# Two narrow products of a fused attention, mixture-of-experts and scan kernel, run over all 128 rows

## The chip, the cores and the metric

One core of a Trainium2 chip runs the kernel. The metric is the device time of one execution in microseconds; the median of three runs is given.

## The reference, cut to what matters

The input x has 8 batches of 512 tokens of 128 features. It passes through four layers, each added to its input after a layer norm:

```python
x = x + attention(layernorm(x))          # xpos rotation, softmax, decay mask
x = x + ffn(layernorm(x))                # 64 routed experts (8 chosen), 2 shared
x = x + scan(layernorm(x))               # 32 states, 512 steps of tanh
x = x + ffn(layernorm(x))                # the same weights again
```

The parts that matter here are the offsets of two layers:

```python
# ffn: for each expert e with gate weight cw[e] (zero where not chosen)
h   = silu(xf @ w1[e] + b1[e]) @ w2[e] + b2[e]
acc = acc + cw[e][:, None] * h
# scan: the outputs of a token
y = states @ C_w.T + C_b + x @ D_w.T + D_b
```

So the ffn's output holds the sum over the experts of the gate times b2[e], a product of the 64 gates of each token with a 64x128 matrix, and the scan's output holds C_b + D_b for every token.

## The kernel before, in words

Activations lie in SBUF for the whole run (tile `res`, tokens on partitions). First all eight batches go through attention. Then the two ffn layers are worked off as 16 chunks of 512 tokens (`JOBS`: seven chunks of the first layer, then alternately one of the second and one of the first), with the scan between them: its 512 steps run on VectorE (L807, `step`) and ScalarE (L659), each step needing the one before.

A chunk has 20 hidden blocks of 128 features (4 of the shared experts, 16 of the routed ones), and one block is one slot of the kernel's order. In a slot TensorE makes the first product of block n (`first_product`, three products L1021 to L1023 of high and low parts in the fast format float32r, with 512 columns each), and four slots behind it the second product (`second_product`), which adds the block to the chunk's output in PSUM. Between the two, ScalarE applies SiLU (L643), VectorE multiplies with the gate (L783), ScalarE makes the high part (L653) and GpSimd (L577) or VectorE (L793) the low part, for 12 or 7 of the 20 blocks; the other blocks use one full-precision product (L1005), which TensorE issues as two instructions.

All engines walk through the same slots (`slots`), and within a slot each engine issues its main work, its late work and then the stages that are due there (`slot`, tables `ATTEND`, `PREPARE`, `FINISH`, `SCAN_IN`, `SCAN_OUT`). Each engine's queue is in that order, and semaphores do the rest. A stage that matters here is `finish`: at slot 7 of the next chunk VectorE adds the chunk's transposed output to `res` (L817), and it waits for TensorE's transposes (L919) there.

Two groups of products are narrower than the rest.

- The experts' offsets b2. Gates and offsets are split in a high and a low part. `b2hl` holds the high part in partitions 0 to 63 and the low part in 64 to 127; `gate_hi` holds the gates' high part twice, in both halves; `gate_lo` holds the gates' low part on 64 partitions. At block `B2_AT` = 10 of each chunk's second product, L991 multiplies all 128 rows of `b2hl` with `gate_hi`, and L992 the first 64 rows of `b2hl` with `gate_lo`. GpSimd makes both parts of the gates (L565, L567). L996 is the next product, of the block's high part, whose weights are another tile.
- The scan's offsets C_b and D_b. They lie in partitions 0 and 1 of a tile of 34 partitions (`cd`, high part in `cdhl`) and once more in partitions 32 and 33 (`CD_LOW`), where the low part is made; the partitions between hold zeros. L1058 multiplies a tile of ones with `cdhl`, 34 rows and 512 columns, as the first product of the scan's output (stage `direct`, once for each of the 8 chunks); eight instructions L1060 (four full-precision products with 128 columns) follow it, and the states' product L1065 comes a slot later.

GpSimd's memsets (L499 to L503) are its first work, ahead of the first inverse deviation (L507); the last of them releases SyncE's loads of the constants (L459). ScalarE's casts of ones and offsets (L627 to L630) and VectorE's low parts (L770, L771) run once, during attention; TensorE waits for them (L1014) ahead of the first hidden product.

```python
989:                if j == B2_AT:
991:                    nc.tensor.matmul(y[:], b2hl[:], gate_hi[:], start=False, stop=False)
992:                    nc.tensor.matmul(y[:], b2hl[0:NE], gate_lo[:], start=False, stop=False)
```

Of the kernel before, what the change touches and what calls it, by code (L numbers as in the profile page):

```python
# [12 lines left out]
P = 128  # L13
# [77 lines left out]


CD_LOW = 32

STEPS_IN, SLOTS_IN = 21, 8
KEEP = 1
# [116 lines left out]
def program(nc, X, Wqk, Wv, ropes, Dtab, ident, W1, W2, B1, B2, SB2, RW, RB, Acol, BwT, Bb, Ck, CD, DwT,  # L213
            gates, out):
    ctx = ExitStack()
    with ctx:
# [27 lines left out]
        bwT = sb("bwT", [P, STATE])  # L244
        bb = sb("bb", [P, 1])
        ck = sb("ck", [P, G, D])
        cd = sb("cd", [CD_LOW + 2, D])
        cdhl = sb("cdhl", [CD_LOW + 2, G, D], F32R)
        ones = sb("ones", [CD_LOW + 2, P])
        onesr = sb("onesr", [CD_LOW + 2, P], F32R)  # L250
        dwT = sb("dwT", [P, D])
        mhalf = sb("mhalf", [P, 4])

# [41 lines left out]
        spread = sb("spread", [P, NGB, GC, 512])  # L295
        yT = sb("yT", [P, 512])
        gate_hi = sb("gate_hi", [2 * NE, 512], F32R)
        gate_lo = sb("gate_lo", [NE, 512], F32R)
        xh = [sb(f"xh{i}", [P, 512], F32R) for i in range(2)]
        xl = [sb(f"xl{i}", [P, 512], F32R) for i in range(2)]  # L300
        gateT = [sb(f"gateT{i}", [2 * NE, 512]) for i in range(2)]
# [196 lines left out]
        def _(pool):  # L498
            nc.gpsimd.memset(p[:, 0], 0.0).then_inc(idle_ready, 1)  # L499
            nc.gpsimd.memset(mhalf[:], -0.5)  # L500
            nc.gpsimd.memset(ones[:], 1.0)
            nc.gpsimd.memset(cd[:], 0.0)
            nc.gpsimd.memset(st[:, TI - 1, :, P - 1], 0.0).then_inc(consts_ready, 1)  # L503

            def inv_std(n, i=0):
# [42 lines left out]
            def stages(s, tick):  # L548
                attend(s)
                for i, task in enumerate(("prepare1", "prepare2")):  # L550
                    for c in due(s, task, "normalise"):
                        inv_std(job(i, c))
                        ln_apply(job(i, c), block_of(c), xn)
                    for c in due(s, task, "high"):
                        q = job(i, c)
                        if q >= 2:
                            pool.wait_ge(hid_done, (q - 1) * NH)
                        pool.wait_ge(emptied[S0], fills(S0, task, "transpose", c) + 1)
                        nc.gpsimd.tensor_scalar(xh[q % 2][:], xT[:], 1.0, 0.0, ALU.mult, ALU.add).then_inc(xh_ready, 1)
                    for c in due(s, task, "gate_parts"):  # L560
                        q = job(i, c)
                        if q > 0:
                            pool.wait_ge(used, (q - 1) * NH + B2_AT + 1)
                        pool.wait_ge(gates_twice[q % 2], 16 * (q // 2 + 1))
                        nc.gpsimd.tensor_scalar(gate_hi[:], gateT[q % 2][:], 1.0, 0.0, ALU.mult, ALU.add).then_inc(gate_parts, 1)  # L565
                        pool.wait_ge(gate_parts, 2 * q + 1)
                        nc.gpsimd.tensor_tensor(gate_lo[:], gateT[q % 2][0:NE], gate_hi[0:NE].bitcast(F32),  # L567
                                                ALU.subtract).then_inc(gate_parts, 1)
                for c in due(s, "scan_in", "aggregate"):
                    inv_std(c, 1)  # L570
# [125 lines left out]
        def _(dve):  # L696
# [19 lines left out]
            def attend(s):  # L716
                for i in range(TI):
                    for b in due(s, "attend", f"maximum{i}"):
                        bank = of_tile(i)[0]
                        dve.wait_ge(filled[bank], fills(bank, "attend", f"score{i}", b) + 1)  # L720
                        if b > 0:
                            dve.wait_ge(exp_ready, TI * (b - 1) + i + 1)
                        nc.vector.tensor_reduce(nmax[:, i:i + 1], ps[bank][:], AX_X, ALU.max, negate=True).then_inc(max_ready, 1)
                for i, what in enumerate("qk"):
                    for b in due(s, "attend", f"rotate_{what}"):
                        if b == 0 and i == 0:
                            dve.wait_ge(w_rope, 16)
                        dve.wait_ge(raw_ready[i], b + 1)
                        if b > 1:
                            dve.wait_ge(qk_ready, 2 * (b - 2) + i + 1)  # L730
                        bank = PROJECTED[i]
                        nc.vector.tensor_tensor(rot[:, b % 2, i], ps[bank][:], rope[:, 2 * i], ALU.mult).then_inc(emptied[bank], 1)
                for i in range(TI):
                    for b in due(s, "attend", f"decay{i}"):
                        bank = of_tile(i)[1]
                        if b == 0 and i == 0:
                            dve.wait_ge(w_decay, 16)
                        dve.wait_ge(filled[bank], fills(bank, "attend", f"weights{i}", b) + 1)
                        if b > 0:
                            dve.wait_ge(filled[7], b)  # L740
                        decays = dtab[:, i * P:i * P + 4 * P]
                        nc.vector.tensor_tensor(pd[:, i], ps[bank][:], decays, ALU.mult).then_inc(emptied[bank], 1)
                for b in due(s, "attend", "scale"):
                    dve.wait_ge(exp_ready, TI * (b + 1))
                    if b > 0:
                        dve.wait_ge(emptied[7], b)
                    nc.vector.reciprocal(rinv[:], rsum[:]).then_inc(rinv_ready, 1)
                for b in due(s, "attend", "x"):
                    dve.wait_ge(filled[7], b + 1)
                    dve.wait_ge(rinv_ready, b + 1)  # L750
                    for i in range(TI):
                        last = nc.vector.scalar_tensor_tensor(res[:, i, b], ps[7][:, i * P:(i + 1) * P], rinv[:, i:i + 1],
                                                              res[:, i, b], ALU.mult, ALU.add)
                    last.then_inc(emptied[7], 1)
                for b in due(s, "attend", "stats"):
                    dve.wait_ge(x_in[b], 16)
                    ln_stats(b, res[:, :, b], 2)
                for b in due(s, "attend", "aggregate"):
                    if b > 1:
                        dve.wait_ge(xna_ready, b - 1)  # L760
                    ln_aggregate(b, 2)
                for b in due(s, "attend", "nmean"):
                    dve.wait_ge(rstd_ready[2], b + 1)
                    nc.vector.scalar_tensor_tensor(nmean[:, b % 2], mv[ln(2, b)][:, :, 0], -1.0, rstd[ln(2, b)][:], ALU.mult,
                                                   ALU.mult).then_inc(ln_step[2], 1)
                if s == CONSTANTS_LOW:
                    dve.wait_ge(w_ffn, ALL_FFN)
                    nc.vector.tensor_tensor(sb2sum[:], sb2[:, 0:1], sb2[:, 1:2], ALU.add)
                    dve.wait_ge(offsets_step, 1)
                    nc.vector.tensor_tensor(b2hl[NE:], b2[NE:], b2h[NE:].bitcast(F32), ALU.subtract)  # L770
                    nc.vector.tensor_tensor(cdhl[CD_LOW:], of_batches(cd[CD_LOW:]), cdhl[CD_LOW:].bitcast(F32),  # L771
                                            ALU.subtract).then_inc(offsets_step, 1)

            def main(s):
# [141 lines left out]
        def _(pe):  # L916
# [66 lines left out]
            def second_product(q, j):  # L983
                n = q * NH + j
                y = y_ps[q % 2]
                cols = slice(j * D, (j + 1) * D)
                if j == 0 and q < 2:
                    pe.wait_ge(exp_ready, TI * NB)
                if j == B2_AT:
                    pe.wait_ge(gate_parts, 2 * q + 2)  # L990
                    nc.tensor.matmul(y[:], b2hl[:], gate_hi[:], start=False, stop=False)  # L991
                    nc.tensor.matmul(y[:], b2hl[0:NE], gate_lo[:], start=False, stop=False)  # L992
                if j in SPLIT[q]:
                    high, low = hid_hi[:, n % NPB], hid_lo[:, n % NPB]
                    pe.wait_ge(hi_ready, nth(SPLIT, q, j))
                    nc.tensor.matmul(y[:], w2l[:, cols], high, start=(j == 0), stop=False)  # L996
                    nc.tensor.matmul(y[:], w2h[:, cols], high, start=False, stop=False)  # L997
                    if j in LO_POOL[q]:
                        pe.wait_ge(lo_pool, nth(LO_POOL, q, j))
                    else:  # L1000
                        pe.wait_ge(lo_dve, nth(LO_DVE, q, j))
                    nc.tensor.matmul(y[:], w2h[:, cols], low, start=False, stop=(j == NH - 1)).then_inc(used, 1)  # L1002
                else:
                    wait_hidden(pe, q, j)
                    nc.tensor.matmul(y[:], w2[:, cols], hid[:, n % NSB], start=(j == 0),  # L1005
                                     stop=(j == NH - 1)).then_inc(used, 1)
# [133 lines left out]
```

## Time and profile before

| | |
|---|---|
| median of 3 runs | 697.46 us (695.67 to 697.55) |
| profiled execution | 695.32 us |
| its span, first to last instruction | 693.5 us |
| mean granted TensorE clock | 0.997 of full speed |
| TensorE matmul busy | 667.6 us, 96% of the span |
| VectorE busy | 503.4 us, 73% |
| ScalarE busy | 446.6 us, 64% |
| GpSimd busy | 322.1 us, 46% |

The span is the time in which the profile shows instructions; the execution's own time is 1.8 us longer. Engines in the rows: PE is TensorE's matmul, PEld its weight load (which overlaps PE), DVE is VectorE, ACT ScalarE, POOL GpSimd, SP SyncE. L12 is line 12 of the kernel. Matmuls are pipelined and their ends are modelled, so a matmul's duration is longer than the distance to the next start, and a busy PE is not PE at its peak.

### The profile page before, as it was taken

Reading aid. Unit: us, or ns where it says so; the run is one execution under the profiler, and the core shown is the slowest. Engines: PE = TensorE matmul, PEld = TensorE weight load, DVE = VectorE, ACT = ScalarE, POOL = GpSimd, SP = SyncE. Lnnn points to the kernel's source line nnn. Section 1 sums busy time; section 2 is a strip of 40 time slices with the busy share of each in tenths; the row PEclk is TensorE's granted clock in tenths of the full one; section 3 lists DMA queues with packets and bytes.
Section 4 is the critical chain, followed back from the end, with each engine's and each line's share of the span. In section 5 each row is a group of like instructions: output and inputs, shape, how many; then the busy total and the mean of one; then the engine's idle time right before and its main releaser. Section 6 shows DMA issues by size and latency. Waiting matters only on the chain.

```text
span 693.5 us, 10307 instructions
## 1 busy us (share of the span) xinstructions
PE 667.6 (96%) x2913; PEld 456.6 (66%) x2913; DVE 503.4 (73%) x1676; ACT 446.6 (64%) x1186; POOL 322.1 (46%) x307
## 2 busy tenths in 40 slices
PE   8999989899999899999989999999999999999997
PEld 4677767676666656666656576666766667777664
DVE  3777797659577887859696958687686866676563
ACT  5666635566557667766767666777667774666663
POOL 3767651554544435353626343544335352635242
PEclk9999999999999999999999999999999999999999
DMA  6743205648483829091837457483919391939390
GB/s 203 181 100 104 47 17 121 138 96 163 95 164 86 173 52 206 25 215 22 185 75 168 91 127 147 90 169 79 195 28 214 73 212 29 209 89 214 88 213 16
DMA packets 54112, 85.24 MB, mean 123 GB/s; under 512 B 6692, under 2 KB 15528, under 8 KB 53928
## 3 DMA queue, kind: packets, MB, share of 16 engines
q1 hardware_dynamic: 54056, 84.60, 56.5%
q8 instruction: 23, 0.38, 0.2%
q14 instruction: 33, 0.27, 0.1%
HBM read 76.18 MB, written 4.19 MB: 116 GB/s over the span
## 4 chain that ended last, share of the span: by engine, by line
PE 79%; DVE 13%; issue 3%; ACT 3%; POOL 2%; POOLq 0%; DVEq 0%
PE bank L1005 18%; PE bank L1021 9%; PE bank L1023 9%; PE bank L1022 9%; PE bank L919 6%; PE bank L1002 4%; PE bank L996 4%; PE bank L946 4%; PE bank L997 3%; PE bank L937 3%; DVE hid L783 3%; PE bank L970 2%; DVE u L807 2%; PE bank L1048 1%; PE bank L981 1%
## 5 line engine op out<-in xcount | busy, mean ns | idle before, releaser
L577 POOL TENSOR_TENSOR hid_lo<-hid,hid_hi 128x512 fp32r<-128x512 f32 x112 | 144.0, 1286 | 294.3 <-ACT hid_hi L653 294.3
L643 ACT ACTIVATE bank<-bank,b 128x512 f32<-128x512 f32 x256 | 167.0, 652 | 74.2 <-PE bank L1023 72.1
L783 DVE TENSOR_TENSOR hid<-bank,spread 128x512 f32<-128x512 f32 x256 | 174.4, 682 | 46.3 <-PE bank L1002 27.9
L1005 PE MATMUL bank<-hid,w 128*128 128x512 f32 x366 | 186.7, 592 | 0.0
L1021 PE MATMUL bank<-xh,w1l 128*128 128x512 f32 x320 | 178.3, 557 | 0.8 <-DVE hid L783 0.8
L807 DVE SCALAR_TENSOR_TENSOR u<-st,aexp,bank 128x2 f32<-128x2 f32 x512 | 108.1, 211 | 76.8 <-ACT st L659 74.2
L659 ACT ACTIVATE st<-u 128x2 f32<-128x2 f32 x512 | 103.7, 203 | 92.6 <-DVE u L807 92.4
L1022 PE MATMUL bank<-xl,w1h 128*128 128x512 f32 x320 | 126.5, 395 | 0.0
L1023 PE MATMUL bank<-xh,w1h 128*128 128x512 f32 x320 | 126.2, 394 | 0.0
L1021 PEld LDWEIGHTS bank<-xh,w1l 128*128 128x128 f32 x320 | 60.5, 189 | 37.8 <-issue 21.5
L653 ACT CAST hid_hi<-hid 128x512 fp32r<-128x512 f32 x137 | 83.4, 609 | 1.0 <-DVE hid L783 0.9
L1022 PEld LDWEIGHTS bank<-xl,w1h 128*128 128x128 f32 x320 | 60.7, 190 | 30.4 <-issue 25.4
L1005 PEld LDWEIGHTS bank<-hid,w 128*128 128x128 f32 x366 | 69.0, 188 | 16.6 <-issue 0.5
L1023 PEld LDWEIGHTS bank<-xh,w1h 128*128 128x128 f32 x320 | 60.1, 188 | 14.6
L1002 PE MATMUL bank<-hid_lo,w2h 128*128 128x512 f32 x137 | 55.7, 406 | 4.8 <-POOL hid_lo L577 4.5
L996 PE MATMUL bank<-hid_hi,w2l 128*128 128x512 f32 x137 | 56.0, 409 | 0.0
L997 PE MATMUL bank<-hid_hi,w2h 128*128 128x512 f32 x137 | 54.0, 394 | 0.0
L507 POOL TENSOR_TENSOR rstd<-veps,mhalf 128x4 f32<-128x4 f32 x32 | 32.7, 1023 | 45.6 <-DVE veps L714 44.8
L643 ACT ACTIVATE hid<-bank,b 128x512 f32<-128x512 f32 x64 | 43.4, 678 | 14.1 <-PE bank L1023 14.1
L513 POOL TENSOR_SCALAR xn<-res,mv,rstd 128x128 f32<-128x128 f32 x64 | 50.7, 802 | 1.7
L946 PEld LDWEIGHTS bank<-v,pd 128*128 128x128 f32 x256 | 32.0, 197 | 7.4 <-issue 7.3
L946 PE MATMUL bank<-v,pd 128*128 128x128 f32 x256 | 33.8, 281 | 2.9 <-issue 2.9
(104 smaller groups left out, 868.3 us busy)
## 6 DMA issues: line engine op xcount, KB each, us to landing
spread<-gates SPq DMA_DIRECT2D x256, 256.0 KB, 9.3
turned<-raw SPq DMA_DIRECT2D x32, 128.0 KB, 2.3
w<-W SPq DMA_DIRECT2D x10, 256.0 KB, 3.0
res<-X SPq DMA_DIRECT2D x8, 256.0 KB, 4.2
gates<-gateT SPq DMA_DIRECT2D x16, 128.0 KB, 2.2
gateT<-gates SPq DMA_DIRECT2D x16, 128.0 KB, 6.2
out<-res SPq DMA_DIRECT2D x8, 256.0 KB, 9.8
rope<-ropes SPq DMA_DIRECT2D x1, 1024.0 KB, 7.4
```

The source lines that it names most:

```text
L577: nc.gpsimd.tensor_tensor(hid_lo[:, n % NPB], hid[:, n % NSB], hid_hi[:, n % NPB].bitcast(F32), ALU.subtract).then_inc(lo_pool, 1)
L643: nc.scalar.activation(act_out, hid_ps[n % NHP][:], ACT.Silu, bias=b1[:, j:j + 1]).then_inc(silu_ready, 1)
L659: nc.scalar.activation(st[:, c, :, t], u[:], ACT.Tanh).then_inc(st_ready, 1)
L783: nc.vector.tensor_tensor(hid[:, n % NSB], hid_ps[n % NHP][:], spread[:, r // GC % NGB, r % GC], ALU.mult).then_inc(gated_ready, 1)
L807: nc.vector.scalar_tensor_tensor(u[:], before, aexp[:], drive, ALU.mult, ALU.add).then_inc(u_ready, 1)
L946: last = nc.tensor.matmul(ps[7][:, i * P:(i + 1) * P], pd[:, i, k * P:(k + 1) * P], v[:, b % NV, 3 - k], start=(k == 0), stop=(k == 3))
L996: nc.tensor.matmul(y[:], w2l[:, cols], high, start=(j == 0), stop=False)
L1002: nc.tensor.matmul(y[:], w2h[:, cols], low, start=False, stop=(j == NH - 1)).then_inc(used, 1)
L1005: nc.tensor.matmul(y[:], w2[:, cols], hid[:, n % NSB], start=(j == 0), stop=(j == NH - 1)).then_inc(used, 1)
L1021: nc.tensor.matmul(first[:], w1l[:, cols], xh[q % 2][:], start=True, stop=False)
L1022: nc.tensor.matmul(first[:], w1h[:, cols], xl[q % 2][:], start=False, stop=False)
L1023: nc.tensor.matmul(first[:], w1h[:, cols], xh[q % 2][:], start=False, stop=True).then_inc(hid_done, 1)
```

## The change

The tiles `cd`, `cdhl`, `ones` and `onesr` get 128 partitions in place of 34, and `gate_lo` gets 128 in place of 64. The partitions of `cd` beyond the offsets are zero as before, so those of `cdhl` are zero; the added half of `gate_lo` is set to zero once at the start. L992 uses all of `b2hl`, and L1058 all of `cdhl`. The low parts are made on the same partitions as before (`LOW`).

```diff
+LOW = slice(CD_LOW, CD_LOW + 2)
...
-        cd = sb("cd", [CD_LOW + 2, D])
-        cdhl = sb("cdhl", [CD_LOW + 2, G, D], F32R)
-        ones = sb("ones", [CD_LOW + 2, P])
-        onesr = sb("onesr", [CD_LOW + 2, P], F32R)
+        cd = sb("cd", [P, D])
+        cdhl = sb("cdhl", [P, G, D], F32R)
+        ones = sb("ones", [P, P])
+        onesr = sb("onesr", [P, P], F32R)
...
-        gate_lo = sb("gate_lo", [NE, 512], F32R)
+        gate_lo = sb("gate_lo", [2 * NE, 512], F32R)
...
             nc.gpsimd.memset(cd[:], 0.0)
+            nc.gpsimd.memset(gate_lo[:].bitcast(F32), 0.0)
...
-                        nc.gpsimd.tensor_tensor(gate_lo[:], gateT[q % 2][0:NE], gate_hi[0:NE].bitcast(F32),
+                        nc.gpsimd.tensor_tensor(gate_lo[0:NE], gateT[q % 2][0:NE], gate_hi[0:NE].bitcast(F32),
                                                 ALU.subtract).then_inc(gate_parts, 1)
...
-                    nc.vector.tensor_tensor(cdhl[CD_LOW:], of_batches(cd[CD_LOW:]), cdhl[CD_LOW:].bitcast(F32),
+                    nc.vector.tensor_tensor(cdhl[LOW], of_batches(cd[LOW]), cdhl[LOW].bitcast(F32),
                                             ALU.subtract).then_inc(offsets_step, 1)
...
                     nc.tensor.matmul(y[:], b2hl[:], gate_hi[:], start=False, stop=False)
-                    nc.tensor.matmul(y[:], b2hl[0:NE], gate_lo[:], start=False, stop=False)
+                    nc.tensor.matmul(y[:], b2hl[:], gate_lo[:], start=False, stop=False)
```

## Rows read from the trace of the kernel before

**Rows 1.** The page: busy time of TensorE, and engines of the chain that ended last.

```profile
PE 667.6 (96%) x2913; PEld 456.6 (66%) x2913; DVE 503.4 (73%) x1676; ACT 446.6 (64%) x1186; POOL 322.1 (46%) x307
...
PE 79%; DVE 13%; issue 3%; ACT 3%; POOL 2%; POOLq 0%; DVEq 0%
```

**Rows 2.** Groups by form: shapes, count | busy us, mean ns | idle before, releaser.

```profile
L992 PE MATMUL bank<-gate_lo,b2hl 64*128 64x512 f32 x16 | 8.0, 501 | 0.0
...
L1058 PE MATMUL bank<-cdhl,onesr 34*128 34x512 f32 x8 | 4.0, 497 | 0.0
...
L992 PEld LDWEIGHTS bank<-gate_lo,b2hl 64*128 64x128 f32 x16 | 2.9, 183 | 5.9 <-issue 5.9
```

**Rows 3.** Timeline of TensorE around the last L992: start us, us, what.

```profile
675.39 0.40 PE L991 MATMUL bank<-gate_hi,b2hl 128*128 128x512 f32 x1
675.72 0.50 PE L992 MATMUL bank<-gate_lo,b2hl 64*128 64x512 f32 x1
676.15 0.50 PE L996 MATMUL bank<-hid_hi,w2l 128*128 128x512 f32 x1
676.48 0.39 PE L997 MATMUL bank<-hid_hi,w2h 128*128 128x512 f32 x1
676.71 0.40 PE L1002 MATMUL bank<-hid_lo,w2h 128*128 128x512 f32 x1
```

**Rows 4.** Timeline of the weight loads there, idle time before in brackets.

```profile
675.16 0.19 PEld L991 LDWEIGHTS bank<-gate_hi,b2hl 128*128 128x128 f32 x1
675.71 0.18 PEld L992 LDWEIGHTS bank<-gate_lo,b2hl 64*128 64x128 f32 x1 [0.36 <-issue]
```

**Rows 5.** Timeline of TensorE around the fourth L1058.

```profile
403.20 1.02 PE L1005 MATMUL bank<-hid,w 128*128 128x512 f32 x2
404.15 0.50 PE L1058 MATMUL bank<-cdhl,onesr 34*128 34x512 f32 x1
...
405.49 0.48 PE L1021 MATMUL bank<-xh,w1l 128*128 128x512 f32 x1
```

**Rows 6.** The same timeline, one and two slots later.

```profile
406.98 1.05 PE L1065 MATMUL bank<-ck,st 128*128 128x128 f32 x8
407.79 0.47 PE L1021 MATMUL bank<-xh,w1l 128*128 128x512 f32 x1
...
408.57 1.02 PE L1005 MATMUL bank<-hid,w 128*128 128x512 f32 x2
...
409.66 0.39 PE L1022 MATMUL bank<-xl,w1h 128*128 128x512 f32 x1
```

**Rows 7.** The chain that ended last, in order of time: start us, us, what.

```profile
138.79 0.43 PE bank L992
...
243.89 1.28 DVE den L865 x3
...
300.31 0.43 PE bank L1058
...
580.24 0.42 PE bank L1058
...
675.78 0.43 PE bank L992
```

**Rows 8.** VectorE's L817: what ended its idle time (us, times), and one instance.

```profile
  PE bank L919: 15.7, 16
...
343.56 0.69 DVE L817 TENSOR_TENSOR res<-bank,res 128x512 f32<-128x512 f32 x1 [0.34 <-PE bank L919]
```

**Rows 9.** Timeline of GpSimd at the start.

```profile
5.30 1.04 POOL L507 TENSOR_TENSOR rstd<-veps,mhalf 128x4 f32<-128x4 f32 x1 [3.71 <-DVE veps L714]
```

**Rows 10.** Groups by form: GpSimd's low gates and ScalarE's cast of the offsets.

```profile
L567 POOL TENSOR_TENSOR gate_lo<-gateT,gate_hi 64x512 fp32r<-64x512 f32 x16 | 20.7, 1296 | 1.3
...
L630 ACT CAST cdhl<-cd 34x512 fp32r<-34x512 f32 x1 | 0.6, 615 | 0.0
```

**Rows 11.** The scan's steps on VectorE: ns min/median/max, first and last start.

```profile
L807 DVE SCALAR_TENSOR_TENSOR u<-st,aexp,bank x512: 118/216/219, 210.8 to 570.7; 128x2 f32<-128x2 f32 x171
```

## The prediction
> **What bounds the kernel now.** I read the page first [rows 1]: TensorE is busy 667.6 us of a 693.5 us span, so whatever leaves its stream should mostly leave the time; but the chain that ended last is only 79% TensorE and 13% VectorE, so not every TensorE nanosecond counts everywhere. Next come the forms of the instructions that the change touches [rows 2]: of all the 512-column products only L992 (16 times, 64 rows) and L1058 (8 times, 34 rows) run on fewer than 128 rows. Their 500 ns of modelled duration, against 0.40 us for the full-row product just ahead of L992 [rows 3], are not yet a cost, because matmuls overlap; what counts is how far apart the starts lie.
>
> So the third view is TensorE's timeline around one such product [rows 3]. Two full-row products start 0.23 us apart (676.48 and 676.71). Around L992 the three steps are 0.33 (L991 to L992), 0.43 (L992 to L996) and 0.33 (L996 to L997). The weight loads say the same [rows 4]: L991's load starts 0.23 us before its matmul, during the matmul ahead; L992's starts 0.01 us before its own, after 0.36 us without a load. So the stream breaks when it goes from 128 rows to 64, and again when it goes back. The idle time of the loader ahead of L992 adds up to 5.9 us over the 16 sites [rows 2], 0.37 us each: one site looks like the next.
>
> **The 16 low-gate products.** 0.33 + 0.43 + 0.33 = 1.09 us between four starts become three steps of 0.23 to 0.235: 0.70 us. That is 0.39 us a site, 6.2 us over 16.
>
> **The 8 offset products.** L1058 has 34 rows, sits mostly behind a pair of full-precision products (L1005) and ahead of eight 128-column ones (L1060). From the pair's start at 403.20 over L1058 and the eight to L1021 at 405.49 are 2.29 us [rows 5]. The same with full rows has to be put together from two neighbours [rows 6]: a pair and one full-row product of the fast format (L1021), up to the next start (L1022), take from 408.57 to 409.66, 1.09 us; eight 128-column products behind such a product, up to the next L1021, take from 406.98 to 407.79, 0.81 us. The sum is 1.90 us, so again 0.39 us a site, 3.1 us over 8. That another row count and another tile give the same figure is the best sign that the rows are the cause.
>
> Bounds for one site: at the low end nothing, if what broke the stream is not the row count (a rival below); at the high end 0.39 to 0.40 us, as no step can fall below that of full-row products. I take 0.39, since the rows that it rests on are the same kind of product a few instructions away. All 24 sites make 9.4 us of TensorE's stream.
>
> **What of it lies on the path.** The chain of waits, read piece by piece [rows 7], passes through L992 at 12 of its 16 sites (first at 138.79, last at 675.78) and through L1058 at all 8 (300.31 to 580.24). At the other four L992 (244.5, 432.1, 506.9 and 541.0 us) VectorE holds the chain, in the routing's reciprocals and the hidden products (the piece at 243.89 is one), and TensorE waits for it a little later anyway. 20 x 0.39 = 7.8 us.
>
> Then comes what is given back: an earlier TensorE helps only as long as the next engine was really waiting for it. The 16 residual additions L817 all wait for TensorE, 15.7 us in all [rows 8], so the two engines meet once in each chunk. The wait at 343.56 is only 0.34 us, and two sites (312.3 and 320.6) have saved 0.78 by then since the meeting before: 0.44 is lost there. At the other meetings on the chain the waits for TensorE that the trace shows are as long as the saving, within 0.1 us. 7.8 - 0.4 = 7.4 us.
>
> **The small edits.** The extra memset of gate_lo runs on GpSimd ahead of L507, the engine's first work, which VectorE holds up for 3.71 us [rows 9]; a memset of 128x512 can't take longer than a subtraction of that size there, some 1.3 us (L567 over 64 rows has 1.3 us [rows 10]), so it is hidden; without that cover GpSimd's first inverse deviation would come 1.3 us late, once. The same memset stands ahead of the semaphore that lets SyncE load the constants; those loads are queued behind the third batch's turns, so nobody waits. The wider memsets and casts keep their column counts; the longest is the offsets' cast L630, 0.6 us once [rows 10], in ScalarE's attention stage, and were it doubled, that would be 0.6 us once. The subtractions keep their rows. The added rows multiply zeros; no count of instructions on TensorE, wait, DMA or queue order changes. The load of 128 rows lasts 0.19 us, that of 64 rows 0.18 [rows 4], and overlaps the matmul ahead.
>
> The profiled execution took 695.32 us (span 693.5); the median shown is 697.46, 2.1 us or 0.3% above it. 695.32 - 7.4 = 687.9 for such an execution; against the median, 697.46 - 7.4 = 690.1.
>
> One rule speaks against the change. The rows show a 64-row and a 34-row product each taking 0.39 us more of the stream than a full-row one [rows 3, 5, 6]. The Trainium skill, page "TensorE: Matmul & The Clock Gate", section "Why this matters for your kernels", says that a matmul over 32 rows takes the same time as one over 128; by that alone, filling up the rows changes nothing, a sum of zero and 697.46 us. The trace agrees with it for the weight load (0.18 against 0.19 us), and not for the steps around the product.
>
> **Rivals.**
> (a) No effect: the break does not come from the row count but from the place, for instance from loading b2hl twice in a row. The time stays 697.46. For it: at L992 the row count and the repeated tile come together. Against it: L1058 loads another tile in another place and costs the same 0.39 us, and the step behind L992, to a new tile, is the longest. 4%. The page's rule named above is on this rival's side.
> (b) The scan becomes the bound: while its 512 steps run (210.8 to 570.7 us [rows 11]), VectorE and ScalarE pass each step to and fro; if they have no slack, only the 9 sites outside count (7 of L992, 2 of L1058): 9 x 0.39 = 3.5 us, 694.0. For it: the short wait at 343.56. Against: the chain lies on TensorE at 11 of the 15 sites inside. 10%.
> (c) More than I sum: all 24 sites reach the end, because TensorE's own stalls behind VectorE shrink as well: 9.4 us, 688.1. 10%.
> (d) Slower: the break stays, and the full-row load, instead of starting during the matmul ahead, stands in line in front of its own: up to 0.19 us at each of the 20 sites on the chain, 3.8 us, 701.3. It decides once a site loses more than 2.1 / 20 = 0.10 us. Against it: L991's full-row load, one instruction earlier, starts during the matmul ahead. 2%.
>
> **How the numbers follow.** The forecast, 7.4 us less, has 74%. The range reaches from 686.3 (all 24 sites against the fastest run shown, 695.67 - 9.4) to 694.0 (rival b against the median); it leaves out (a), (d) and the outer ends of the runs' spread. About 0.3% (2.1 us) can be told from no change. The forecast, (b) and (c) are beyond it: faster 0.94; (a) is within it: 0.04; (d): slower 0.02.
>
> **What the profile after should show.** L992 and L1058 with 128 rows and about 0.40 us; starts 0.23 us apart from L991 to L1002, and no idle of the loader ahead of L992; 1.90 us from the pair of L1005 over L1058 to L1021; in the scan, shorter waits at L817, some of them gone. If the starts still lie 0.33 and 0.43 apart, the reading of the break was wrong. If they lie 0.23 apart and the time falls by less than 5 us, the step on what reaches the path was wrong, and new waits of TensorE for VectorE's xns or hid should hold the rest.

## The result, and the profile after

The changed kernel takes 689.94 us (median of 4 runs, 688.88 to 690.34) against 697.28 us (4 runs, 695.67 to 697.55): the ratio is 0.9897, 95% interval 0.9878 to 0.9916, 7.3 us less. The profiled execution took 688.88 us with a span of 687.0, where the one before had 695.32 and 693.5. In code lines, everything behind the constant `LOW` stands one line lower, and everything behind the new memset two: L992 is now L994, L1058 is L1060, L817 is L819.

The page after has the same shares, with less chain on TensorE (of [rows 1], 79% have become 75%):

```profile
PE 658.8 (96%) x2913; PEld 457.8 (67%) x2913; DVE 504.2 (73%) x1676; ACT 446.2 (65%) x1186; POOL 322.0 (47%) x308
...
PE 75%; DVE 14%; issue 4%; ACT 3%; POOL 2%; DMA 0%; POOLq 0%; DVEq 0%
```

The groups by form, which answer to [rows 2] (count | busy us, mean ns | idle before):

```profile
L994 PE MATMUL bank<-gate_lo,b2hl 128*128 128x512 f32 x16 | 6.3, 392 | 0.0
...
L1060 PE MATMUL bank<-cdhl,onesr 128*128 128x512 f32 x8 | 5.9, 739 | 0.0
...
L994 PEld LDWEIGHTS bank<-gate_lo,b2hl 128*128 128x128 f32 x16 | 3.0, 188 | 0.7
```

The loader's idle time ahead of the low-gate products fell from 5.9 us to 0.7. Around the last of them the timeline of the weight loads, which answers to [rows 4], has L994's load 0.24 us ahead of its matmul and no idle time:

```profile
669.12 0.19 PEld L993 LDWEIGHTS bank<-gate_hi,b2hl 128*128 128x128 f32 x1
669.35 0.19 PEld L994 LDWEIGHTS bank<-gate_lo,b2hl 128*128 128x128 f32 x1
```

Next, the timeline of TensorE there, which answers to [rows 3]:

```profile
669.35 0.40 PE L993 MATMUL bank<-gate_hi,b2hl 128*128 128x512 f32 x1
669.59 0.39 PE L994 MATMUL bank<-gate_lo,b2hl 128*128 128x512 f32 x1
669.81 0.39 PE L998 MATMUL bank<-hid_hi,w2l 128*128 128x512 f32 x1
670.04 0.40 PE L999 MATMUL bank<-hid_hi,w2h 128*128 128x512 f32 x1
```

From L993 to L999 are 0.69 us, where the kernel before took 1.09: every start is 0.22 to 0.24 us behind the one ahead. Around the fourth offset product, which answers to [rows 5], the timeline reads:

```profile
400.74 1.02 PE L1007 MATMUL bank<-hid,w 128*128 128x512 f32 x2
401.19 0.79 PE L1060 MATMUL bank<-cdhl,onesr 128*128 128x512 f32 x1
401.82 1.05 PE L1062 MATMUL bank<-dwT,xTs 128*128 128x128 f32 x8
402.63 0.48 PE L1023 MATMUL bank<-xh,w1l 128*128 128x512 f32 x1
```

That is 1.89 us from the pair to the next first product, 2.29 before. L1060's duration of 0.79 us is longer than the 0.50 of the narrow one and yet the product costs less: the record starts earlier, while the full-precision pair still runs. It is the best place here to see that a matmul's duration is not its price.

**Where the time went, chunk by chunk.** The 16 residual additions (L817 before, L819 after) are marks of the same work in both traces. The first and the last of them in the timeline of VectorE, before and then after:

```profile
160.47 0.69 DVE L817 TENSOR_TENSOR res<-bank,res 128x512 f32<-128x512 f32 x1 [0.70 <-PE bank L919]
...
690.05 0.69 DVE L817 TENSOR_TENSOR res<-bank,res 128x512 f32<-128x512 f32 x1 [4.80 <-PE bank L919]
```

```profile
160.55 0.69 DVE L819 TENSOR_TENSOR res<-bank,res 128x512 f32<-128x512 f32 x1 [0.66 <-PE bank L921]
...
683.60 0.69 DVE L819 TENSOR_TENSOR res<-bank,res 128x512 f32<-128x512 f32 x1 [4.79 <-PE bank L921]
```

From mark to mark are 529.58 us before and 523.05 after: 6.53 us less. The first mark itself is 0.08 us later although the site ahead of it saved 0.4 us, because the attention stage of this execution ran about 0.5 us longer; the executions below show that this stage varies by more than that whatever the kernel. The gain from each mark to the next, beside what 0.39 us a site on the path promised:

```
mark (us, before)   sites passed              promised   measured
160 to 231          172.9, 208.0                0.78       0.79
231 to 268          244.5 (VectorE's)           0         -0.03
268 to 307          281.4, 300.2                0.78       0.51
307 to 344          312.3, 320.6                0.78       0.17
344 to 380          357.2                       0.39       0.30
380 to 421          393.4, 396.8, 404.2         1.17       1.20
421 to 455          432.1 (VectorE's)           0          0.02
455 to 494          468.4, 484.3                0.78       0.78
494 to 530          499.1, 506.9 (VectorE's)    0.39       0.39
530 to 564          541.0 (VectorE's)           0          0.01
564 to 690          572.4 to 675.7, 6 sites     2.34       2.39
```

Nearly everything arrives where it was promised. What does not, 0.9 us net, is lost between 268 and 380 us.

### The profile page after: what moved, and what is told of

Read it like the earlier page. It is cut to its first block, busy times and chain, and to the rows that moved or that the text cites. A ratio compares the mean times of both kernels' runs of the same rounds, so it can differ in the third digit from the quotient of the medians.

```text
span 687.0 us, 10308 instructions
## 1 busy us (share of the span) xinstructions
PE 658.8 (96%) x2913; PEld 457.8 (67%) x2913; DVE 504.2 (73%) x1676; ACT 446.2 (65%) x1186; POOL 322.0 (47%) x308
## 4 chain that ended last, share of the span: by engine, by line
PE 75%; DVE 14%; issue 4%; ACT 3%; POOL 2%; DMA 0%; POOLq 0%; DVEq 0%
PE bank L1007 18%; PE bank L1023 9%; PE bank L1025 8%; PE bank L1024 8%; PE bank L921 6%; PE bank L948 4%; PE bank L1004 4%; PE bank L998 3%; PE bank L999 3%; DVE hid L785 3%; PE bank L939 3%; DVE u L809 2%; PE bank L972 2%; POOL hid_lo L579 1%; PE bank L1050 1%
## 5 line engine op out<-in xcount | busy, mean ns | idle before, releaser
L579 POOL TENSOR_TENSOR hid_lo<-hid,hid_hi 128x512 fp32r<-128x512 f32 x112 | 144.0, 1286 | 288.7 <-ACT hid_hi L655 288.7
L1023 PE MATMUL bank<-xh,w1l 128*128 128x512 f32 x320 | 177.9, 556 | 1.2 <-DVE hid L785 1.2
L1023 PEld LDWEIGHTS bank<-xh,w1l 128*128 128x128 f32 x320 | 60.6, 189 | 39.4 <-issue 20.9
L1004 PE MATMUL bank<-hid_lo,w2h 128*128 128x512 f32 x137 | 56.2, 410 | 5.4 <-POOL hid_lo L579 5.4
L998 PE MATMUL bank<-hid_hi,w2l 128*128 128x512 f32 x137 | 54.3, 397 | 0.0
L999 PE MATMUL bank<-hid_hi,w2h 128*128 128x512 f32 x137 | 54.1, 395 | 0.0
L1004 PEld LDWEIGHTS bank<-hid_lo,w2h 128*128 128x128 f32 x137 | 25.7, 188 | 18.5 <-POOL hid_lo L579 11.8
```

The lines of the kernel that those rows point to most:

```text
L579: nc.gpsimd.tensor_tensor(hid_lo[:, n % NPB], hid[:, n % NSB], hid_hi[:, n % NPB].bitcast(F32), ALU.subtract).then_inc(lo_pool, 1)
L1023: nc.tensor.matmul(first[:], w1l[:, cols], xh[q % 2][:], start=True, stop=False)
```

## The experiments

For each kernel I give the median against the median of the kernel before on the same chip, and beside it the distance from the first mark to the last in its trace. The distance leaves out the attention stage, and the first site with it.

**1 and 2: each part alone.** The first kernel keeps the 34 rows of the offsets, the second the 64 rows of the low gates:

```diff
 (1) against the kernel before
-        gate_lo = sb("gate_lo", [NE, 512], F32R)
+        gate_lo = sb("gate_lo", [2 * NE, 512], F32R)
...
-                    nc.tensor.matmul(y[:], b2hl[0:NE], gate_lo[:], start=False, stop=False)
+                    nc.tensor.matmul(y[:], b2hl[:], gate_lo[:], start=False, stop=False)
 (2) against the kernel before
-        cdhl = sb("cdhl", [CD_LOW + 2, G, D], F32R)
+        cdhl = sb("cdhl", [P, G, D], F32R)
...
-        onesr = sb("onesr", [CD_LOW + 2, P], F32R)
+        onesr = sb("onesr", [P, P], F32R)
```

> Only the low gates' product runs over 128 rows; the offsets' product keeps 34. My theory (each change of the row count costs TensorE 0.39 us a site, and 12 of the 16 sites lie on the path): steps of 0.23 us around the low gates' product, 1.09 us from L1005's pair over the offsets' product still 2.29 us minus the states' 0 (unchanged), and 12 x 0.39 = 4.7 us less than before, about 692.7 us. Rival (every site counts): 16 x 0.39 = 6.2 us less, 691.1. Rival (the gain sits in the offsets' product alone): no change, 697.3.

> Only the offsets' product runs over 128 rows; the low gates' product keeps 64. My theory: 8 sites, all on the path, 0.39 us each, less up to 0.4 us given back at one meeting: 2.7 to 3.1 us less than before, about 694.3 us; the two parts add up to the whole change. Rival (the gain sits in the low gates' product alone): no change, 697.3. Rival (the parts share one limit): the two single gains add up to clearly more than the 7.3 us of both.

Measured: the gates alone 692.96 us against 697.06, ratio 0.9946 (0.9925 to 0.9967); the offsets alone 693.78, ratio 0.9955 (0.9930 to 0.9981). From mark to mark: 526.16 and 526.80 us, so 3.42 and 2.78 us less than before; together 6.20, and both at once 6.53. The sum is not more than the whole, so the two parts do not share one limit; the 0.33 us between them are spread over the stretches of the table, at most 0.07 in one. With 0.39 us a site, the 11 gate sites on the path behind the first mark would give 4.3 us and the 8 offset sites 3.1. So 0.9 and 0.3 us are missing, and the 4.7 us expected of the gates (the first site included) were too many: by the distance they are 3.8 (3.42, and 0.4 at the first site). Each part brings its own gain, on different sites, and the sites of the part that was left alone look as before: in the first kernel the offsets' product stays at 497 ns and its pair reaches the next first product in 2.30 us:

```profile
402.77 1.02 PE L1006 MATMUL bank<-hid,w 128*128 128x512 f32 x2
403.72 0.50 PE L1059 MATMUL bank<-cdhl,onesr 34*128 34x512 f32 x1
404.15 1.16 PE L1061 MATMUL bank<-dwT,xTs 128*128 128x128 f32 x8
405.07 0.48 PE L1022 MATMUL bank<-xh,w1l 128*128 128x512 f32 x1
```

For the gates the interval of the times, 2.3 to 5.2 us, rules out the 6.2 us of all 16 sites, but it cannot tell how much of their 0.39 us the 12 sites on the path bring; the distance can.

**3: 96 rows.** The tiles of the changed kernel, with the products cut to 96 rows:

```diff
-                    nc.tensor.matmul(y[:], b2hl[:], gate_lo[:], start=False, stop=False)
+                    nc.tensor.matmul(y[:], b2hl[0:96], gate_lo[0:96], start=False, stop=False)
...
-                    nc.tensor.matmul(ps[S1][:], onesr[:], cdhl[:].rearrange("r k d -> r (k d)"), start=True, stop=False)
+                    nc.tensor.matmul(ps[S1][:], onesr[0:96], cdhl[0:96].rearrange("r k d -> r (k d)"), start=True, stop=False)
```

> Both products run over 96 rows in place of 128. Theory A (the break comes with any row count other than that of the neighbours): steps of 0.33, 0.43 and 0.33 us as before, and 697.3 us. Theory B (the break comes only with counts that fit a half of the rows, 64 or fewer; more than that counts as full): steps of 0.23 us as in the changed kernel, and 689.9 us. I give A 40% and B 60%.

Measured: 688.44 us, ratio 0.9878 (0.9849 to 0.9906); from mark to mark 523.25 us. Its timeline around the last low-gate product:

```profile
667.11 0.39 PE L993 MATMUL bank<-gate_hi,b2hl 128*128 128x512 f32 x1
667.34 0.40 PE L994 MATMUL bank<-gate_lo,b2hl 96*128 96x512 f32 x1
667.58 0.40 PE L998 MATMUL bank<-hid_hi,w2l 128*128 128x512 f32 x1
667.81 0.39 PE L999 MATMUL bank<-hid_hi,w2h 128*128 128x512 f32 x1
```

Theory A fell: 96 rows stand among products of 128 without any break. So it is not every change of the number of rows. 34 and 64 rows break the stream, 96 do not; counts between 65 and 95 were not tried. The Trainium skill, page "TensorEngine Tiling (Array Packing)", section "When to Use Tiling", names row tiling for contractions of up to 64, and its section "Key Properties" says that a change of the tiling mode drains the engine. The trace fits both: no break at 96, one on the way in and one on the way out at 64. That the narrow products run in such a mode is not shown: no row here names a mode.

**4: the narrow product twice.** The kernel before, with the 64-row product issued twice in a row; the low gates' offsets count twice in its output.

```diff
                     nc.tensor.matmul(y[:], b2hl[0:NE], gate_lo[:], start=False, stop=False)
+                    nc.tensor.matmul(y[:], b2hl[0:NE], gate_lo[:], start=False, stop=False)
```

> The kernel before with the low gates' product of 64 rows issued twice in a row, so the low gates count twice in the output. My theory (the cost belongs to the change of the row count, once in and once out, not to the narrow product): the two narrow products start 0.23 us apart, a site grows from 1.09 to 1.32 us, and the time by 12 x 0.23 = 2.8 us, to about 700.1. Rival (each narrow product pays by itself): the second adds 0.23 + 0.39 = 0.62 us a site, 7.4 us, 704.7.

Measured: 699.74 us against 697.06, ratio 1.0043 (1.0026 to 1.0059), 2.7 us more; from mark to mark 532.14 us, 2.56 more, for 11 sites 0.23 each. Its timeline:

```profile
679.75 0.40 PE L991 MATMUL bank<-gate_hi,b2hl 128*128 128x512 f32 x1
680.07 0.50 PE L992 MATMUL bank<-gate_lo,b2hl 64*128 64x512 f32 x1
680.41 0.39 PE L993 MATMUL bank<-gate_lo,b2hl 64*128 64x512 f32 x1
680.73 0.50 PE L997 MATMUL bank<-hid_hi,w2l 128*128 128x512 f32 x1
681.07 0.40 PE L998 MATMUL bank<-hid_hi,w2h 128*128 128x512 f32 x1
681.30 0.39 PE L1003 MATMUL bank<-hid_lo,w2h 128*128 128x512 f32 x1
```

From L991 to L998 are 1.32 us, as expected, so a second narrow product adds only the 0.23 us of any product. The distribution was not as I had put it: the two narrow starts are 0.34 us apart, not 0.23. Four steps of 0.32 to 0.34 us show the form of the cost: each break makes two starts late by 0.10 us, the one behind it and the next. With a single narrow product the second late start of the way in and the first of the way out fall on the same step, which is why that one was 0.43 us [rows 3].

**5, 6 and 7: which sites count.** The fifth kernel is the changed one with 64 rows kept in the four chunks where VectorE held the chain; the sixth is the kernel before with 128 rows in those four alone; the seventh is the changed kernel again.

```diff
 (5) against the changed kernel
-                    nc.tensor.matmul(y[:], b2hl[:], gate_lo[:], start=False, stop=False)
+                    rows = slice(0, 2 * NE if q not in (3, 8, 10, 11) else NE)
+                    nc.tensor.matmul(y[:], b2hl[rows], gate_lo[rows], start=False, stop=False)
 (6) against the kernel before, with the tile gate_lo of the changed kernel
-                    nc.tensor.matmul(y[:], b2hl[0:NE], gate_lo[:], start=False, stop=False)
+                    rows = slice(0, 2 * NE if q in (3, 8, 10, 11) else NE)
+                    nc.tensor.matmul(y[:], b2hl[rows], gate_lo[rows], start=False, stop=False)
```

> The changed kernel, but in the four chunks in which VectorE held the chain (numbers 3, 8, 10 and 11) the low gates' product keeps 64 rows. My theory (there TensorE's 0.39 us are waited away a little later): the time of the changed kernel within the runs' spread, 689.9 us, and in the trace the residual additions of those chunks and the next stand no later than in the changed kernel beyond 0.05 us a chunk. Rival (every site counts): 4 x 0.39 = 1.6 us more, 691.5.

> The kernel before, but in chunks 3, 8, 10 and 11 alone the low gates' product has 128 rows. My theory: no gain, the time of the kernel before within its spread, and in the trace each of those four sites starts its products 0.23 us apart while the next residual addition comes at the same time as before, to 0.05 us. Rival (every site counts): 1.6 us less.

> The changed kernel once more, on the same chip as the two others, for the comparison with the one of 12 full-row chunks. My theory: within 0.2% of that one; from the first residual addition to the last its trace is 6.5 us shorter than that of the kernel before, however long the attention stage ahead of it takes. Rival (the attention stage itself has become shorter or longer by the change): the first residual addition is always on the same side of that of the kernel before.

Measured, against 697.01 us: 690.03 (ratio 0.9897, 0.9874 to 0.9919), 696.63 (0.9998, 0.9977 to 1.0018) and 689.94 (0.9895, 0.9871 to 0.9919). From mark to mark: 523.01, 529.61 and 522.95 us. In the sixth kernel the site in chunk 3 is free of the break, and the last mark is as far from the first as before:

```profile
247.18 0.39 PE L992 MATMUL bank<-gate_hi,b2hl 128*128 128x512 f32 x1
247.42 0.39 PE L994 MATMUL bank<-gate_lo,b2hl 128*128 128x512 f32 x1
247.65 0.39 PE L998 MATMUL bank<-hid_hi,w2l 128*128 128x512 f32 x1
247.88 0.39 PE L999 MATMUL bank<-hid_hi,w2h 128*128 128x512 f32 x1
```

```profile
163.47 0.69 DVE L818 TENSOR_TENSOR res<-bank,res 128x512 f32<-128x512 f32 x1 [1.21 <-PE bank L920]
...
693.08 0.69 DVE L818 TENSOR_TENSOR res<-bank,res 128x512 f32<-128x512 f32 x1 [4.80 <-PE bank L920]
```

All 16 of its marks stand 2.98 to 3.04 us behind those of the kernel before: four sites were filled up, and not one mark came closer. The four sites where the chain lay on VectorE are worth nothing, and the other 20 together bring all of the gain: from mark to mark, kernels 5 and 7 differ by 0.06 us. The sixth kernel shows one thing more. Its tile `gate_lo` has 128 partitions at all sites, and the 12 products that use 64 of them keep their break (501 ns; the loader idle 4.4 us ahead of them, 0.37 each). So the rows that are multiplied count, not the size of the tile.

For the seventh kernel's rival, the changed kernel's own two executions would not be enough, as both lie on one side: its first mark is 0.08 and 3.17 us later than that of the kernel before (160.55 and 163.64 against 160.47). The rival falls by two others. The kernel of 96 rows, where the added rows cost nothing either, has the mark at 158.14, on the other side; and the kernel with the narrow product twice, whose attention stage is that of the kernel before, has it 2.0 us later, at 162.48, of which the second product at the site ahead of the mark explains 0.23.

## Why the prediction was right, and where it missed

**The price of a site.** Each had 0.39 us to lose. The low-gate sites lost 0.39 to 0.40 (1.09 to 0.69 us), and seven of the eight offset sites 0.38 to 0.40 (2.29 to 1.89 us); the eighth, at 300.2 us, lost 0.28, because the product ahead of it now comes late (see below). The cause that it named, the change of the row count, is shown in its main part (experiments 1 to 4) and was too wide in its wording: 96 rows are a change of the count, and cost nothing. Rivals (a) and (d) fell: in the changed kernel b2hl is loaded twice in a row without a break, and the full-row load starts during the matmul ahead (669.35 against 669.59).

**What lies on the path.** The chain of waits told 4 sites that are worth nothing from 20 that together bring the gain, shown by experiments 5 and 6. For a single site it was not enough: the one at 320.6 us lies on the chain of the kernel before, and yet, filled up with the other gates in kernel 1, it left the next mark where it was. This step saved the forecast from the 9.4 us of rival (c). Rival (b) fell too: inside the scan the sites on the chain between 380 and 530 us paid in full.

**What is given back.** Here the prediction failed. It took VectorE's wait at L817 for slack: a wait of 0.34 us would let only 0.34 of the 0.78 us through, so 0.44 would go at 343.56, and the wait would vanish. It did not change. It is 0.33 us in the trace after, and all 16 waits add up to 15.5 us in place of 15.7: VectorE comes to the meeting earlier by as much as TensorE does.

```profile
342.20 0.69 DVE L819 TENSOR_TENSOR res<-bank,res 128x512 f32<-128x512 f32 x1 [0.33 <-PE bank L921]
```

The prediction also misread the other meetings, whose waits it called as long as the saving within 0.1 us. At 493.76 the wait is 0.34 us as well, with two sites (0.78 us) since the meeting ahead; at 421.08 it is 0.91 and at 601.60 0.71, with three sites (1.17 us) each. By its own rule another 1.2 us would have been lost there. All three stretches paid in full. The first of these meetings, before and after:

```profile
493.76 0.69 DVE L817 TENSOR_TENSOR res<-bank,res 128x512 f32<-128x512 f32 x1 [0.34 <-PE bank L919]
```

```profile
490.10 0.69 DVE L819 TENSOR_TENSOR res<-bank,res 128x512 f32<-128x512 f32 x1 [0.34 <-PE bank L921]
```

What takes back the time is another wait: TensorE's load of a hidden block's low part waits for GpSimd, which makes that part (L579). In the stretch that loses, from 268 to 380 us, the kernel before has one such wait (0.18 us, at 332.97), and the changed kernel has five:

```profile
292.71 0.19 PEld L1004 LDWEIGHTS bank<-hid_lo,w2h 128*128 128x128 f32 x1 [0.23 <-POOL hid_lo L579]
298.99 0.19 PEld L1004 LDWEIGHTS bank<-hid_lo,w2h 128*128 128x128 f32 x1 [0.37 <-POOL hid_lo L579]
323.57 0.19 PEld L1004 LDWEIGHTS bank<-hid_lo,w2h 128*128 128x128 f32 x1 [0.70 <-POOL hid_lo L579]
331.59 0.19 PEld L1004 LDWEIGHTS bank<-hid_lo,w2h 128*128 128x128 f32 x1 [0.28 <-POOL hid_lo L579]
373.93 0.19 PEld L1004 LDWEIGHTS bank<-hid_lo,w2h 128*128 128x128 f32 x1 [0.30 <-POOL hid_lo L579]
```

TensorE's lead over its old time shrinks at these five places, by 0.06, 0.21, 0.5, 0.1 and 0.1 us in their order, and nowhere else in the stretch by more than 0.02. The longest lies behind the site of 320.6 us. The changed kernel's timeline of TensorE there:

```profile
322.92 0.40 PE L999 MATMUL bank<-hid_hi,w2h 128*128 128x512 f32 x1
323.57 0.50 PE L1004 MATMUL bank<-hid_lo,w2h 128*128 128x512 f32 x1 [0.26 <-POOL hid_lo L579]
323.91 0.40 PE L1023 MATMUL bank<-xh,w1l 128*128 128x512 f32 x1
```

The chain of waits of the same execution ahead of that row (start us, us, what):

```profile
317.67 1.32 DVE den L867 x3
318.98 0.54 DVE res L892
319.53 0.59 DVE hid L785
...
321.64 0.51 ACT hid_hi L655
...
322.23 1.30 POOL hid_lo L579
...
323.57 0.50 PE bank L1004
```

From L999 to the L1023 behind it are 0.99 us, where the kernel before took 0.50 (324.88 to 325.38). TensorE, by two filled-up sites 0.8 us further ahead of its old time than at the mark ahead, runs into a low part that stands at the end of a chain over VectorE (reciprocals, residual addition, hidden block), ScalarE and GpSimd, and waits for it. Before, it came late enough to lose no more than 0.03 us there. So a fifth place joined the four where VectorE holds the chain. The start of L1004 is late by 0.42 us, and that of the next product by 0.11 more; a load that comes no earlier than its matmul delays two starts here, as it does around a narrow product.

Between 307 and 344 us 0.61 of 0.78 us are lost in this way. The single parts agree: this stretch gains nothing with the gates' site of 320.6 alone (kernel 1), 0.16 us with the offsets' site of 312.3 alone (kernel 2) and 0.17 with both. That the forecast had 0.44 us of loss in the same stretch is luck, as its reason was another. Together with 0.27 us between 268 and 307 and 0.09 between 344 and 380 the loss is 0.97 us; the other stretches measure 0.09 more than promised, and 0.9 us net remain in place of the forecast 0.4. What stands behind GpSimd's part at the four smaller waits stays open. The sum by the trace is thus 7.8 - 0.9 = 6.9 us: 6.53 from mark to mark and 0.4 at the first site. The forecast was 7.4, and the medians say 7.3 with an interval of 5.9 to 8.5 us, which tells neither from the other; that the two agree to 0.1 us is luck as well.

**The small edits** cost nothing that shows. GpSimd's memset of `gate_lo` took 0.53 us, and the first inverse deviation came at 5.32 us in place of 5.30 [rows 9]:

```profile
1.50 0.53 POOL L504 MEMSET gate_lo<- 128x512 f32 x1
...
5.32 1.04 POOL L509 TENSOR_TENSOR rstd<-veps,mhalf 128x4 f32<-128x4 f32 x1 [3.25 <-DVE veps L716]
```

**What the profile after should show**: two points missed beside the waits at L817. The offsets' product was to have a duration of 0.40 us; it has 0.74 in the mean, as a modelled time behind the full-precision pair. And the new waits of TensorE are for GpSimd's low part, not for the VectorE results (xns, hid) where the prediction would have looked for them. The chain's share of TensorE fell from 79% to 75%, of which it had said nothing.

## What to carry to other kernels

In a stream of full-row matmuls, look for the few with 64 rows or less: fill them up with zeros (96 and 128 rows were tried here and cost the same), or put them side by side, since the price is paid on the way in and on the way out, not per product (here 0.39 us for a lone one). Read the price from the distances between starts, over several of them, never from a matmul's duration. Count a site only if the chain of waits passes through it, and after that look at the operands that TensorE needs just behind it: where one of them is ready with less time to spare than the saving, the rest of the saving is waited away. The wait of the engine that reads TensorE's results is no measure of this.

## What the runs showed that I had not expected

The attention stage is what makes one execution of this kernel differ from another. The first mark stood between 158.14 and 163.64 us in nine profiled executions, 5.5 us apart, in no order that follows the change, while the distance from the first to the last mark was the same to 0.1 us wherever the work was the same (529.58 and 529.61; 523.05, 522.95 and 523.01). Single runs of the kernel before lay between 691.95 and 698.51 us, a spread nearly as large as the effect. So the distance between two marks shows effects of 0.1 us that the times cannot. What makes the attention stage vary stays open.
